# Ten tables looked up and sixteen gathered, in place of eleven and fifteen

## The chip, the cores and the metric

One core of one Trainium2 chip. The metric is the device time of one execution in microseconds (us), lower is better; of several runs the median is given. A profiled execution gives the trace. Engines in the trace: PE is TensorE's matmuls, PEld its weight loads, DVE is VectorE, ACT is ScalarE, POOL is GpSimd, SP is the queue that issues most transfers.

## The reference

A recommendation tower for a batch of 512, with 128 numbers for each feature:

```python
e = jnp.stack([tbl_0[ids[:, 0]], ..., tbl_25[ids[:, 25]]], axis=1)   # 26 rows per sample
sd = einsum('bfd,bd->bf', e, x); ss = einsum('bfd,bgd->bfg', e, e)   # x: dense features
h = concatenate([x, sd, ss upper triangle, x], axis=1)
h = maximum(h @ W_top1 + b_top1, 0); h = maximum(h @ W_top2 + b_top2, 0)
y = h @ W_top3
```

Seven tables have 1000 rows, ten have 1250, eight have 12500 and one has 125000.

## The kernel before, in words

The batch is cut into T = 4 tiles of 128 samples. Every sample has 27 vectors (26 table rows and the dense features), which the kernel brings into one tile ET: 128 partitions (the vector's elements) by 512 samples by 28 columns, one column per vector. They come there in two ways.

**Gathered tables** (15, all large ones and some of 1250 rows): POOL issues one indirect DMA for each table and batch tile, L265, 60 in all, tile by tile (`for t`, `for k`). The rows land with samples on partitions. PE turns them four at a time (`transposes(i)`, L550 to L562, i = 0 to 15; i // 4 is the batch tile), after waiting for the gathers of that batch of four (L555), and ACT copies the four to ET (`features(i)`). The dense features `xr` are loaded as rows too and are the fourth member of every fourth batch (`XS`, L556 to L560), so that batch has three gathers.

**Looked-up tables** (`PICKED`, the 11 smallest: j = 0 to 6 have 1000 rows, j = 7 to 10 have 1250): the whole table is loaded (`raw`), in 8 or 10 chunks of 128 rows. For every chunk a one-hot of 128 x 512 is made from the ids (DVE L468, or in two steps on ACT L353 and L358 for the chunks in `ACT_CHUNKS`), and two matmuls take the chunk's rows out: one with the table's high part `hi` (ACT L273), one with its low part `lo` (DVE L452), lines L509 and L513. In `look_up(j)` PE takes them in the order of the chunks. On DVE `one_hot(j)` makes eight one-hots for a table and places three `lo` parts between them (`SPACED`): two of table j, and the first of table j + 1; between the other one-hots it waits for the one before (L467). Results are gathered in pairs of tables (`GROUPS`) in PSUM, in three places in turn (`place(g)`: GP0, GP1, L), and `picked(g)` on ACT copies a pair to ET. The last table, j = 10, stands alone in its group. Its first 256 samples are looked up in phase one (half-width matmuls), the other 256 in `late(cs)`, between the first products (L670 to L677); `picked_late` copies them.

Phase one is `for j in range(NP)` on PE (L666 to L669): `look_up(j)`, then the transposes that `AFTER_TABLE` names after that table. Phase two is written out by hand (L670 to L724): `products(t, m)` (L564, the 27 x 27 Gram matrices, 64 small matmuls a call, four calls for a tile), DVE's `swap(t)` that orders the pairs, `pair_transposes`, `layer1`, `layer2`, and the remaining `transposes(8)` to `transposes(15)`. `products(t, 0)` waits for all columns of its tile (L567, L568). PE executes in order: what stands behind a wait waits too.

The SP queue loads table j + 4 when table j's `lo` parts are done, and ids likewise (`next_table`, `next_ids`, four buffers). Into this order are put `wd` and `xT` (after the loads for table NP - 3), `wp` and the bias (after NP - 2), and last `w2s`, `b2s`, `w3s`.

Below, T(i) is `transposes(i)`, gather n is the n-th gather of POOL counted from 1, and table j is counted from 0.

Of the kernel before, what the change touches and what calls it, by code (L numbers as in the profile page):

```python
# [4 lines left out]
P = 128  # L5
F = 26
NF = F + 1
SLOT = 32
T = 4
# [7 lines left out]
QB = 4  # L17
TABLE_ROWS = [12500, 1250, 125000, 12500, 1250, 1000, 12500, 1250, 1250, 12500, 12500, 1000, 1000, 1000,
              1250, 12500, 1250, 12500, 12500, 1250, 1000, 1250, 1250, 1250, 1000, 1000]
NP = 11  # L20


PICKED = sorted(range(F), key=lambda f: TABLE_ROWS[f])[:NP]
GATHERED = [f for f in range(F) if f not in PICKED]
NGA = len(GATHERED)
SLOTS = GATHERED + [F] + PICKED
CH = [-(-TABLE_ROWS[f] // P) for f in PICKED]
MAXCH = max(CH)
ACT_CHUNKS = ((), (0, 1), (6, 7), (3, 7), (6, 7), (3, 7), (6, 7), (4, 9), (4, 9), (4, 9), (4, 9))
SPACED = (0, 3, 4)  # L30
WARM = 26
BUF = 4
# [3 lines left out]
ROW_TILES = 2  # L36
H1, H2 = 512, 256

XS = NGA
NB = -(-(NGA + 1) // QB)  # L40

AFTER_TABLE = {1: (0,), 3: (1,), 4: (2,), 5: (3,), 7: (4,), 8: (5,), 9: (6,), 10: (7,)}

TURNS = [("rows", i) for i in range(10)] + [("pairs", 0), ("rows", 10), ("rows", 11), ("pairs", 1),
         ("rows", 12), ("rows", 13), ("pairs", 2), ("rows", 14), ("rows", 15), ("pairs", 3)]
# [2 lines left out]
def groups():  # L48

    out = []  # L50
    for j in range(NP):
        slot = NGA + 1 + j
        if out and slot % 2 == 1:
            out[-1].append(j)
        else:
            out.append([j])
    return out
# [2 lines left out]
GROUPS = groups()  # L60


def dlrm_kernel(nc, x, x_t, ids, ids_picked, tables, w_pairs, w_dense, b1, w2, b2, w3, out):


    fp32, fp32r, i32 = mybir.dt.float32, mybir.dt.float32r, mybir.dt.int32
# [2 lines left out]
    with ExitStack() as ctx:  # L69
        def sb(name, shape, dt=fp32):  # L70
            return ctx.enter_context(nc.sbuf_tensor(name, shape, dt))
# [4 lines left out]
        def sem(name):  # L76
            return ctx.enter_context(nc.semaphore(name))

        idx = sb("idx", [P, T, F], i32)
        rows = sb("rows", [P, ROW_TILES, NGA, P])  # L80
        xr = sb("xr", [P, T, P])
        idp = sb("idp", [P, BUF, T, P], i32)
        key = sb("key", [P, len(set(CH)), MAXCH])
        keyi = sb("keyi", [P, len(set(CH)), MAXCH], i32)
# [25 lines left out]
        GP = [ps(f"GP{i}", [P, SLOT, SLOT]) for i in range(2)]  # L110
        L = ps("L", [P, 2, 512])

        s_ids, s_x, s_xr, s_wp, s_wd, s_w2, s_bw = (sem(n) for n in ("s_ids", "s_x", "s_xr", "s_wp", "s_wd", "s_w2", "s_bw"))
        s_gath = [[sem(f"s_gath{t}_{n}") for n in range(NB)] for t in range(T)]
        s_zero = sem("s_zero")
        s_ident = sem("s_ident")
# [32 lines left out]

        def place(g):  # L150

            return flat(g % 3) if g % 3 < 2 else L[:, :, :].rearrange("p b n -> p (b n)")

        def bank_of(j):
            g = group_of(j)
# [11 lines left out]
        def last_turned(i):  # L167

            return TP[(turn("pairs", T - 1) + i) % 2][0:ZP, 0, :]

        def turn(kind, n):
            return TURNS.index((kind, n))

        def slots(n):

            return range(QB * n, min(QB * n + QB, NGA + 1))

        def used(j):

# [26 lines left out]
        @block.sync  # L206
        def _(sp):

            sp.dma_start(idx[:, :, :], ids.rearrange("(p t) f -> p t f", t=T)).then_inc(s_ids, 16)

            def next_table(j):

                sp.wait_ge(s_lo, LO_PARTS * (j - BUF + 1))
                load_table(sp, j)

            def next_ids(j):

                for e in range(2):
                    sp.wait_ge(s_hot[e], built(e, j - BUF, CH[j - BUF] - 1))
                load_ids(sp, j)  # L220

            load_ids(sp, 0)
            half = CH[0] // 2
            first = tables[PICKED[0]].rearrange("(p c) d -> p c d", p=P)
            sp.dma_start(raw[:, 0, 0:half, :], first[:, 0:half, :]).then_inc(s_raw[0][0], 16)
            sp.dma_start(raw[:, 0, half:CH[0], :], first[:, half:CH[0], :]).then_inc(s_half, 16)
            for j in range(1, BUF):
                load_table(sp, j)
                load_ids(sp, j)
            sp.dma_start(xr[:, :, :], x.rearrange("(p t) d -> p t d", t=T)).then_inc(s_xr, 16)  # L230
            next_ids(BUF)
            next_table(BUF)
            next_table(BUF + 1)
            for j in range(BUF + 2, NP):
                next_table(j)
                next_ids(j - 1)
                if j == NP - 3:
                    sp.dma_start(wd[:, :, :], w_dense.rearrange("a k n -> k a n")).then_inc(s_wd, 16)
                    sp.dma_start(xT[:, :, :], x_t).then_inc(s_x, 16)
                if j == NP - 2:  # L240
                    sp.dma_start(wp[0:ZP, :, :], w_pairs.rearrange("i k n -> k i n")).then_inc(s_wp, 16)
                    sp.dma_start(wp[ZP:ZP + 1, ZT - 1, :], b1.rearrange("(a n) -> a n", a=1)).then_inc(s_wp, 16)
            next_ids(NP - 1)
            sp.dma_start(w2s[:, :, :], w2.rearrange("(c k) n -> k c n", k=P)).then_inc(s_w2, 16)
            sp.dma_start(b2s[:, :], b2.rearrange("(a n) -> a n", a=1).to_broadcast([P, H2])).then_inc(s_bw, 16)
            sp.dma_start(w3s[:, :], w3.rearrange("n a -> a n").to_broadcast([P, H2])).then_inc(s_bw, 16)
            sp.wait_ge(s_y, T)
            sp.dma_start(out.rearrange("(p t) a -> p (t a)", t=T), y[:, :]).then_inc(s_out, 16)
            sp.wait_ge(s_out, 16)
# [21 lines left out]
        def _(act):  # L271
# [53 lines left out]
            def picked(g):  # L325

                js = GROUPS[g]
                first = NGA + 1 + js[0]
                act.wait_ge(s_used, used(js[-1] + 1))
                if g == len(GROUPS) - 1:  # L330
                    copy(ET[:, 0:NT // 2, first], place(g)[:, 0:NT // 2]).then_inc(s_pc, 1)
                    return
                copy(ET[:, :, first:first + len(js)],
                     place(g)[:, 0:512 * len(js)].rearrange("d (k n) -> d n k", k=len(js))).then_inc(s_pc, 1)

            def picked_late():

                act.wait_ge(s_late, 1)
                copy(ET[:, NT // 2:NT, NGA + NP], place(len(GROUPS) - 1)[:, 512:512 + NT // 2]).then_inc(s_pc, 1)

            def one_hot(j):

# [21 lines left out]
            for j in range(NP):  # L364
                if j + 2 < NP:
                    split_hi(j + 2)
                if 1 < j + 1 < NP:
                    one_hot(j + 1)
                if j >= 1:
                    for i in AFTER_TABLE.get(j - 1, ()):  # L370
                        features(i)
                    if j - 1 in [js[-1] for js in GROUPS]:
                        picked(group_of(j - 1))
# [124 lines left out]
        def _(pe):  # L498
# [34 lines left out]
            def late(cs):  # L533

                j = NP - 1
                half = place(len(GROUPS) - 1)[:, 512:512 + NT // 2]
                for c in cs:
                    moving = hot[:, (used(j) + c) % RING, NT // 2:NT]
                    nc.tensor.matmul(half, hi[:, j % SPLITS, c, :], moving, start=c == 0, stop=False)  # L539
                    last = nc.tensor.matmul(half, lo[:, j % SPLITS, c, :], moving, start=False, stop=c == CH[j] - 1)  # L540
                if cs[-1] == CH[j] - 1:
                    last.then_inc(s_late, 1)
# [7 lines left out]
            def transposes(i):  # L550

                t, n = i // NB, i % NB
                fs = slots(n)
                k = turn("rows", i)
                pe.wait_ge(s_gath[t][n], 16 * len([f for f in fs if f != XS]))  # L555
                if XS in fs and t == 0:  # L556
                    pe.wait_ge(s_xr, 16)
                evicted(k)
                for f in fs:
                    src = xr[:, t, :] if f == XS else rows[:, t % ROW_TILES, f, :]  # L560
                    last = nc.tensor.transpose(TP[k % 2][:, f - fs[0], :], src, ident[:, :])  # L561
                last.then_inc(s_tp, 1)  # L562

            def products(t, m):  # L564

                if m == 0:
                    pe.wait_ge(s_et, NB * (t + 1))  # L567
                    pe.wait_ge(s_pc, len(GROUPS) + t // 2)  # L568
                    if t >= 2:
                        pe.wait_ge(s_g, 4 * (t - 1))  # L570
                for r in range(8 * m, 8 * m + 8):
                    for q in range(P // SLOT):
                        e = ET[:, P * t + SLOT * q + r, 0:NF]
                        last = nc.tensor.matmul(GP[t % 2][SLOT * q:SLOT * q + NF, r, 0:NF], e, e, start=True, stop=True)  # L574
                if m == 3:
                    last.then_inc(s_gram, 1)
# [9 lines left out]
            def layer1(t, parts):  # L586

                if parts[0] == 0:
                    if t == 0:
                        pe.wait_ge(s_wds, 1)  # L590
                        pe.wait_ge(s_x, 16)
                        pe.wait_ge(s_wp, 32)
                        pe.wait_ge(s_pc, len(GROUPS))
                    else:
                        pe.wait_ge(s_h1, t)
                for part in parts:
# [41 lines left out]
            def layer2(t, cs=range(H1 // P)):  # L638

                if cs[0] == 0:  # L640
                    if t == 0:
                        pe.wait_ge(s_w2, 16)
                        pe.wait_ge(s_pc, len(GROUPS) + 1)
                    if t >= 1:
                        pe.wait_ge(s_h2, t)
                    if t == T - 1:
# [119 lines left out]
```

## Time and profile before

| what | us |
|---|---|
| median of 3 runs | 116.73 (115.69 to 119.47) |
| the profiled execution, its own time | 116.47 |
| its span, first to last instruction | 114.6 |
| outside the span | 1.9 |
| PE / DVE / ACT / POOL busy | 102.1 / 63.3 / 59.4 / 64.8 |

Times in rows are from the span's start. A timeline row has start, duration, engine, line, operation, output and input, count, and in brackets the idle time before it and what ended it. A matmul's duration is modelled and overlaps with the next, so its pace is read from the starts. The strips of the page cut the span into 40 slices of 2.86 us; a digit is the busy share in tenths.

### The profile page before, as it was taken

To read this page: it belongs to the slowest core of one execution; us is meant where nothing else is said; L and a number is where in the kernel's file an instruction comes from. 1 tells how busy PE (TensorE), PEld (TensorE's weight loads), DVE (VectorE), ACT (ScalarE), POOL (GpSimd) and SP (SyncE) were. 2 spreads that over 40 slices of the span, in tenths; PEclk is the share of its full clock that TensorE was granted. 3 is DMA by queue.
4 is the path that set the end of the run, shared out by engine and by line. 5 is a ranking of instruction groups with operands and counts; after the bars stand their busy time and mean duration, and the time that the engine had idled before them with its cause. 6 is when DMAs were issued, how large, how long until landed. Compare 5 with 4: busy or idle time off the path is not lost.

```text
span 114.6 us, 3552 instructions
## 1 busy us (share of the span) xinstructions
PE 102.1 (89%) x1508; PEld 82.0 (72%) x1508; DVE 63.3 (55%) x152; ACT 59.4 (52%) x89; POOL 64.8 (57%) x68
## 2 busy tenths in 40 slices
PE   4999799999999999899899776989869989996990
PEld 4986587876887665585678655988767879785960
DVE  3099999999999979999940080162000820009101
ACT  4049899999999997699930223022102243200310
POOL 3778778677777777787877767767740000000000
PEclk9999999999999999999999999999999999999999
DMA  1899998598799999731112212211220000000000
GB/s 57 226 345 389 388 387 281 164 350 243 174 357 335 262 277 294 258 97 52 46 46 73 53 46 56 69 47 46 63 57 6 6 3 0 6 6 0 6 0 1
DMA packets 7278, 15.95 MB, mean 139 GB/s; under 512 B 1726, under 2 KB 2494, under 8 KB 7262
## 3 DMA queue, kind: packets, MB, share of 16 engines
q1 hardware_dynamic: 5342, 11.79, 31.6%
q0 software_dynamic: 1920, 3.94, 12.6%
q8 instruction: 12, 0.20, 0.7%
q14 instruction: 4, 0.03, 0.1%
HBM read 15.72 MB, written 0.00 MB: 137 GB/s over the span
## 4 chain that ended last, share of the span: by engine, by line
PE 73%; DVE 6%; DMA 6%; ACT 5%; issue 5%; SPq 2%; DVEq 0%; ACTq 0%
PE GP L509 13%; PE GP L513 11%; PE GP L574 10%; PE L L603 8%; PE L L652 7%; PE TP L561 6%; DMA idp<-in_ids_picked 6%; PE L L509 4%; PE L L513 4%; DVE hot L468 3%; PE L L598 3%; PE GP L633 2%; PE L L539 2%; DVE lo L452 2%; ACT dist L353 1%
## 5 line engine op out<-in xcount | busy, mean ns | idle before, releaser
L265 POOL DMA_INDIRECT rows<-in_tbl,idx x60 | 64.0, 1066 | 19.1 <-issue 18.0
L468 DVE TENSOR_SCALAR hot<-idp,key 128x512 fp32r<-128x512 int32 x76 | 36.6, 498 | 7.1 <-DMA idp<-in_ids_picked 4.3
L509 PE MATMUL GP<-hot,hi 128*128 128x512 f32 x70 | 28.2, 419 | 1.5 <-ACT hot L358 0.6
L513 PE MATMUL GP<-hot,lo 128*128 128x512 f32 x70 | 26.4, 393 | 0.0
L408 DVE STREAM_TRANSPOSE G<-GP 128x672 f32<-128x672 f32 (+3 forms) x16 | 7.1, 484 | 32.6 <-PE GP L574 32.6
L509 PEld LDWEIGHTS GP<-hot,hi 128*128 128x128 f32 x70 | 13.0, 187 | 9.5 <-DVE hot L468 2.5
L452 DVE TENSOR_TENSOR lo<-raw,hi 128x384 fp32r<-128x384 f32 (+2 forms) x33 | 17.5, 538 | 0.0
L273 ACT ACTIVATE hi<-raw 128x1024 fp32r<-128x1024 f32 (+2 forms) x12 | 12.8, 1064 | 7.0 <-DMA raw<-in_tbl 7.0
L574 PE MATMUL GP<-ET 128*27 128x27 f32 x1024 | 12.8, 192 | 2.8 <-issue 2.8
L574 PEld LDWEIGHTS GP<-ET 128*27 128x27 f32 x1024 | 10.6, 104 | 5.8 <-issue 4.2
L353 ACT ACTIVATE dist<-idp,key 128x512 f32<-128x512 int32 x20 | 14.5, 724 | 0.5
L273 ACT ACTIVATE ET<-TP 128x512 f32<-128x512 f32 x16 | 9.4, 594 | 10.1 <-PE TP L561 10.1
L513 PEld LDWEIGHTS GP<-hot,lo 128*128 128x128 f32 x70 | 13.0, 188 | 2.1 <-DVE lo L452 0.2
L358 ACT ACTIVATE hot<-dist 128x512 fp32r<-128x512 f32 x20 | 12.7, 634 | 0.6
L603 PE MATMUL L<-zT,wp 117*128 117x128 f32 (+1 forms) x72 | 10.2, 277 | 1.0 <-ACT zT L273 1.0
L509 PE MATMUL L<-hot,hi 128*128 128x512 f32 (+1 forms) x26 | 9.8, 384 | 0.6 <-DVE hot L468 0.4
L603 PEld LDWEIGHTS L<-zT,wp 117*128 117x128 f32 (+1 forms) x72 | 9.0, 191 | 1.4 <-ACT zT L273 1.4
L561 PE MATMUL TP<-ident,rows 128*128 128x128 f32 x60 | 9.3, 275 | 0.0
L513 PE MATMUL L<-hot,lo 128*128 128x512 f32 (+1 forms) x26 | 8.9, 350 | 0.0
L305 ACT ACTIVATE h1T<-L 128x512 f32<-128x512 f32 x3 | 1.8, 598 | 13.6 <-PE L L603 13.6
L652 PE MATMUL L<-w2s,h1T 128*128 128x256 f32 x32 | 8.1, 390 | 0.5 <-ACT h1T L305 0.5
L561 PEld LDWEIGHTS TP<-ident,rows 128*128 128x128 f32 x60 | 7.2, 141 | 1.3
(52 smaller groups left out, 84.6 us busy)
## 6 DMA issues: line engine op xcount, KB each, us to landing
raw<-in_tbl SPq DMA_DIRECT2D x6, 512.0 KB, 6.7
idp<-in_ids_picked SPq DMA_DIRECT2D x11, 256.0 KB, 7.9
raw<-in_tbl SPq DMA_DIRECT2D x4, 640.0 KB, 7.0
rows<-in_tbl,idx POOLq DMA_INDIRECT x60, 5.2
wp<-in_w_pairs SPq DMA_DIRECT2D x1, 702.0 KB
raw<-in_tbl SPq DMA_DIRECT2D x2, 256.0 KB, 5.0
wd<-in_w_dense SPq DMA_DIRECT2D x1, 512.0 KB, 8.3
w2s<-in_W_top SPq DMA_DIRECT2D x1, 512.0 KB, 13.8
```

The costliest lines, as they stand in the source:

```text
L265: pool.indirect_dma_start(out=rows[:, t % ROW_TILES, k, :], out_offset=None, in_=tables[f], in_offset=bass.IndirectOffsetOnAxis(ap=idx[:, ...
L273: return nc.scalar.activation(dst, src, ACT.Copy)
L353: nc.scalar.activation(dist[:, :], idp[:, j % BUF, :, :].rearrange("k t p -> k (t p)"), ACT.Abs, bias=key[:, kind(j), c:c + 1], scale=-1.0 ...
L358: nc.scalar.activation(hot[:, q % RING, :], dist[:, :], ACT.Relu, bias=1.0, scale=-1.0).then_inc(s_hot[0], 1)
L452: nc.vector.tensor_tensor(lo[:, j % SPLITS, a:b, :], raw[:, j % BUF, a:b, :], hi[:, j % SPLITS, a:b, :].bitcast(fp32), ALU.subtract).then_ ...
L468: nc.vector.tensor_scalar(hot[:, q % RING, :], row, key[:, kind(j), c:c + 1], None, ALU.is_equal).then_inc(s_hot[1], 1)
L509: nc.tensor.matmul(bank_of(j)[:, 0:n], hi[:, b, c, :], hot[:, (used(j) + c) % RING, 0:n], start=c == 0, stop=False)
L513: nc.tensor.matmul(bank_of(j)[:, 0:n], lo[:, b, c, :], hot[:, (used(j) + c) % RING, 0:n], start=False, stop=c == CH[j] - 1).then_inc(s_use ...
L561: last = nc.tensor.transpose(TP[k % 2][:, f - fs[0], :], src, ident[:, :])
L574: last = nc.tensor.matmul(GP[t % 2][SLOT * q:SLOT * q + NF, r, 0:NF], e, e, start=True, stop=True)
L603: last = nc.tensor.matmul(L[:, 0, n:n + P], wp[0:k, i, n:n + P], zT[0:k, t % 2, i, :], start=False, stop=i == ZT - 1)
L652: last = nc.tensor.matmul(L[:, 1, 0:H2], h1T[:, t % 2, c, :], w2s[:, c, :], start=c == 0 and t < T - 1, stop=c == H1 // P - 1)
```

## The change

One table (j = 10, 1250 rows) goes from the looked-up to the gathered: NP 11 to 10, gathers 60 to 64. The dense features no longer come as rows: `xr` and its load are gone, every batch of four is four gathers, and ACT copies `xT` (already needed for layer 1, now loaded where `xr` was) into ET's last column (`dense`). T(4) to T(7) stand after tables 6, 7, 8, 9 in place of 7, 8, 9, 10. The last group is now a pair (8, 9), of which table 9 has its second half looked up late, in another PSUM bank; `picked_late` is two copies, and some waits on `s_pc` count them. The load of `xT` behind `wd` is gone; `wd` and `wp` now follow the loads of tables 7 and 8 in place of 8 and 9.

```diff
-NP = 11
+NP = 10
-SLOTS = GATHERED + [F] + PICKED
+SLOTS = GATHERED + PICKED + [F]
-AFTER_TABLE = {1: (0,), 3: (1,), 4: (2,), 5: (3,), 7: (4,), 8: (5,), 9: (6,), 10: (7,)}
+AFTER_TABLE = {1: (0,), 3: (1,), 4: (2,), 5: (3,), 6: (4,), 7: (5,), 8: (6,), 9: (7,)}
...
-            return flat(g % 3) if g % 3 < 2 else L[:, :, :].rearrange("p b n -> p (b n)")
+            k = (g + 3 - len(GROUPS) % 3) % 3
+            return flat(k) if k < 2 else L[:, :, :].rearrange("p b n -> p (b n)")
...
+        def late_bank():
+
+            return flat(1)[:, 512:512 + NT // 2]
...
-            sp.dma_start(xr[:, :, :], x.rearrange("(p t) d -> p t d", t=T)).then_inc(s_xr, 16)
+            sp.dma_start(xT[:, :, :], x_t).then_inc(s_x, 16)
...
                     sp.dma_start(wd[:, :, :], w_dense.rearrange("a k n -> k a n")).then_inc(s_wd, 16)
-                    sp.dma_start(xT[:, :, :], x_t).then_inc(s_x, 16)
...
-                copy(ET[:, :, first:first + len(js)],
-                     place(g)[:, 0:512 * len(js)].rearrange("d (k n) -> d n k", k=len(js))).then_inc(s_pc, 1)
+                both = place(g).rearrange("d (k n) -> d n k", k=2)
+                copy(ET[:, 0:n, first:first + 2], both[:, 0:n, :]).then_inc(s_pc, 1)
...
-                copy(ET[:, NT // 2:NT, NGA + NP], place(len(GROUPS) - 1)[:, 512:512 + NT // 2]).then_inc(s_pc, 1)
+                copy(ET[:, NT // 2:NT, NGA + NP - 1], late_bank()).then_inc(s_pc, 1)
+                copy(ET[:, NT // 2:NT, NGA + NP - 2], place(len(GROUPS) - 1)[:, NT // 2:NT]).then_inc(s_pc, 1)
+
+            def dense():
+
+                act.wait_ge(s_x, 16)
+                copy(ET[:, :, NF - 1], xT[:, :, :].rearrange("d t p -> d (t p)")).then_inc(s_xe, 1)
...
+                    if j == 4:
+                        dense()
...
-                half = place(len(GROUPS) - 1)[:, 512:512 + NT // 2]
+                half = late_bank()
+                if cs[0] == 0:
+                    pe.wait_ge(s_pc, len(GROUPS) - 1)
...
-                pe.wait_ge(s_gath[t][n], 16 * len([f for f in fs if f != XS]))
-                if XS in fs and t == 0:
-                    pe.wait_ge(s_xr, 16)
+                pe.wait_ge(s_gath[t][n], 16 * QB)
...
-                    pe.wait_ge(s_pc, len(GROUPS) + t // 2)
+                    pe.wait_ge(s_pc, len(GROUPS) + (0, 1, 2, 2)[t])
+                    if t == 0:
+                        pe.wait_ge(s_xe, 1)
```

## Rows read from the trace of the kernel before

**Rows 1.** The page's strips in 40 slices, tenths busy; PEclk is the granted clock.

```profile
PE   4999799999999999899899776989869989996990
...
DVE  3099999999999979999940080162000820009101
...
POOL 3778778677777777787877767767740000000000
PEclk9999999999999999999999999999999999999999
DMA  1899998598799999731112212211220000000000
```

**Rows 2.** Timeline of DVE: idle before table 8, starts of tables 9 and 10, end.

```profile
41.57 0.48 DVE L468 TENSOR_SCALAR hot<-idp,key 128x512 fp32r<-128x512 int32 x1 [0.64 <-DMA idp<-in_ids_picked]
...
47.47 0.54 DVE L468 TENSOR_SCALAR hot<-idp,key 128x512 fp32r<-128x512 int32 x1
...
53.03 0.48 DVE L468 TENSOR_SCALAR hot<-idp,key 128x512 fp32r<-128x512 int32 x1
...
58.06 0.68 DVE L487 TENSOR_TENSOR wds<-wd 128x512 f32<-128x512 f32 x1
```

**Rows 3.** Timeline of PE, phase one: table 7, T(4), T(7), first products.

```profile
36.76 0.39 PE L509 MATMUL GP<-hot,hi 128*128 128x512 f32 x1
36.98 0.39 PE L513 MATMUL GP<-hot,lo 128*128 128x512 f32 x1
...
42.01 0.60 PE L561 MATMUL TP<-ident,rows 128*128 128x128 f32 x4
...
58.78 0.49 PE L561 MATMUL TP<-ident,rows 128*128 128x128 f32 x3
...
60.01 0.86 PE L574 MATMUL GP<-ET 128*27 128x27 f32 x64
```

**Rows 4.** Timeline of PE, phase two: T(15) and the products behind it.

```profile
95.92 0.49 PE L561 MATMUL TP<-ident,rows 128*128 128x128 f32 x3
...
97.34 0.74 PE L574 MATMUL GP<-ET 128*27 128x27 f32 x64
```

**Rows 5.** Timeline of POOL: gathers 1, 20, 24, 40 and 60, of 60.

```profile
2.81 1.10 POOL L265 DMA_INDIRECT rows<-in_tbl,idx  x1 [1.16 <-DMA idx<-in_ids]
...
31.13 1.26 POOL L265 DMA_INDIRECT rows<-in_tbl,idx  x1 [0.30 <-issue]
...
36.68 0.94 POOL L265 DMA_INDIRECT rows<-in_tbl,idx  x1 [0.30 <-issue]
...
58.67 0.94 POOL L265 DMA_INDIRECT rows<-in_tbl,idx  x1 [0.30 <-issue]
...
83.83 0.94 POOL L265 DMA_INDIRECT rows<-in_tbl,idx  x1 [0.30 <-issue]
```

**Rows 6.** DMA issues, last number us to landing: gathers 20, 24, and 70 to 80 us.

```profile
rows<-in_tbl,idx POOLq DMA_INDIRECT x1, 7.2
...
rows<-in_tbl,idx POOLq DMA_INDIRECT x1, 7.8
...
rows<-in_tbl,idx POOLq DMA_INDIRECT x9, 2.6
```

**Rows 7.** DMA issues of SP at 30.03 (ids 8) and 33.73 us (table 10).

```profile
idp<-in_ids_picked SPq DMA_DIRECT2D x1, 256.0 KB, 11.5
...
raw<-in_tbl SPq DMA_DIRECT2D x1, 640.0 KB, 13.1
```

**Rows 8.** Timeline of SP: when table 9's load is issued.

```profile
29.60 0.33 SPq L198 DMA_DIRECT2D raw<-in_tbl  x1
```

**Rows 9.** Timeline of ACT: table 10's high part, the late copy, T(8)'s copy.

```profile
46.82 1.28 ACT L273 ACTIVATE hi<-raw 128x1280 fp32r<-128x1280 f32 x1 [1.48 <-DMA raw<-in_tbl]
...
65.29 0.66 ACT L273 ACTIVATE ET<-L 128x256 f32<-128x256 f32 x1 [5.23 <-PE L L540]
66.55 0.60 ACT L273 ACTIVATE ET<-TP 128x512 f32<-128x512 f32 x1 [0.59 <-PE TP L561]
```

More of the change, by code:

```diff
@@ L25 @@
 NGA = len(GATHERED)
-SLOTS = GATHERED + [F] + PICKED
+SLOTS = GATHERED + PICKED + [F]
 CH = [-(-TABLE_ROWS[f] // P) for f in PICKED]
 MAXCH = max(CH)
-ACT_CHUNKS = ((), (0, 1), (6, 7), (3, 7), (6, 7), (3, 7), (6, 7), (4, 9), (4, 9), (4, 9), (4, 9))
+ACT_CHUNKS = ((), (0, 1), (6, 7), (3, 7), (6, 7), (3, 7), (6, 7), (4, 9), (4, 9), (4, 9))
 SPACED = (0, 3, 4)
@@ L37 @@
 H1, H2 = 512, 256
-XS = NGA
-NB = -(-(NGA + 1) // QB)
-AFTER_TABLE = {1: (0,), 3: (1,), 4: (2,), 5: (3,), 7: (4,), 8: (5,), 9: (6,), 10: (7,)}
+NB = NGA // QB
+AFTER_TABLE = {1: (0,), 3: (1,), 4: (2,), 5: (3,), 6: (4,), 7: (5,), 8: (6,), 9: (7,)}
 TURNS = [("rows", i) for i in range(10)] + [("pairs", 0), ("rows", 10), ("rows", 11), ("pairs", 1),
@@ L51, in groups @@
     for j in range(NP):
-        slot = NGA + 1 + j
+        slot = NGA + j
         if out and slot % 2 == 1:
@@ L60, with dlrm_kernel @@
 GROUPS = groups()
-def dlrm_kernel(nc, x, x_t, ids, ids_picked, tables, w_pairs, w_dense, b1, w2, b2, w3, out):
+def dlrm_kernel(nc, x_t, ids, ids_picked, tables, w_pairs, w_dense, b1, w2, b2, w3, out):
     fp32, fp32r, i32 = mybir.dt.float32, mybir.dt.float32r, mybir.dt.int32
@@ L80, in dlrm_kernel @@
         rows = sb("rows", [P, ROW_TILES, NGA, P])
-        xr = sb("xr", [P, T, P])
         idp = sb("idp", [P, BUF, T, P], i32)
@@ L111, in dlrm_kernel @@
         L = ps("L", [P, 2, 512])
-        s_ids, s_x, s_xr, s_wp, s_wd, s_w2, s_bw = (sem(n) for n in ("s_ids", "s_x", "s_xr", "s_wp", "s_wd", "s_w2", "s_bw"))
+        s_ids, s_x, s_xe, s_wp, s_wd, s_w2, s_bw = (sem(n) for n in ("s_ids", "s_x", "s_xe", "s_wp", "s_wd", "s_w2", "s_bw"))
         s_gath = [[sem(f"s_gath{t}_{n}") for n in range(NB)] for t in range(T)]
@@ L174, in slots @@
         def slots(n):
-            return range(QB * n, min(QB * n + QB, NGA + 1))
+            return range(QB * n, QB * n + QB)
         def used(j):
@@ L327, in picked @@
                 js = GROUPS[g]
-                first = NGA + 1 + js[0]
+                first = NGA + js[0]
+                n = NT if g < len(GROUPS) - 1 else NT // 2
                 act.wait_ge(s_used, used(js[-1] + 1))
-                if g == len(GROUPS) - 1:
-                    copy(ET[:, 0:NT // 2, first], place(g)[:, 0:NT // 2]).then_inc(s_pc, 1)
-                    return
-                copy(ET[:, :, first:first + len(js)],
-                     place(g)[:, 0:512 * len(js)].rearrange("d (k n) -> d n k", k=len(js))).then_inc(s_pc, 1)
+                both = place(g).rearrange("d (k n) -> d n k", k=2)
+                copy(ET[:, 0:n, first:first + 2], both[:, 0:n, :]).then_inc(s_pc, 1)
             def picked_late():
                 act.wait_ge(s_late, 1)
-                copy(ET[:, NT // 2:NT, NGA + NP], place(len(GROUPS) - 1)[:, 512:512 + NT // 2]).then_inc(s_pc, 1)
+                copy(ET[:, NT // 2:NT, NGA + NP - 1], late_bank()).then_inc(s_pc, 1)
[3 more added lines that the diff above has]
+                copy(ET[:, :, NF - 1], xT[:, :, :].rearrange("d t p -> d (t p)")).then_inc(s_xe, 1)
             def one_hot(j):
@@ L554, in transposes @@
                 k = turn("rows", i)
-                pe.wait_ge(s_gath[t][n], 16 * len([f for f in fs if f != XS]))
-                if XS in fs and t == 0:
-                    pe.wait_ge(s_xr, 16)
+                pe.wait_ge(s_gath[t][n], 16 * QB)
                 evicted(k)
                 for f in fs:
-                    src = xr[:, t, :] if f == XS else rows[:, t % ROW_TILES, f, :]
-                    last = nc.tensor.transpose(TP[k % 2][:, f - fs[0], :], src, ident[:, :])
+                    last = nc.tensor.transpose(TP[k % 2][:, f - fs[0], :], rows[:, t % ROW_TILES, f, :], ident[:, :])
                 last.then_inc(s_tp, 1)
@@ L592, in layer1 @@
                         pe.wait_ge(s_wp, 32)
-                        pe.wait_ge(s_pc, len(GROUPS))
+                        pe.wait_ge(s_pc, len(GROUPS) + 2)
                     else:
@@ L642, in layer2 @@
                         pe.wait_ge(s_w2, 16)
-                        pe.wait_ge(s_pc, len(GROUPS) + 1)
+                        pe.wait_ge(s_pc, len(GROUPS) + 2)
                     if t >= 1:
@@ L749 @@
     arrays["w_dense"] = np.ascontiguousarray(np.stack([w1[0:P], w1[-P:]]))
-    x = arrays["r_dense_features"]
+    x = arrays.pop("r_dense_features")
     arrays["x_t"] = np.ascontiguousarray(x.reshape(P, T, P).transpose(2, 1, 0))
@@ L761 @@
     out = nc.dram_tensor("out_0", (batch, 1), mb.dt.float32, kind="ExternalOutput").ap()
-    dlrm_kernel(nc, ap["r_dense_features"], ap["x_t"], ap["ids"], ap["ids_picked"], [ap[f"tbl_{f}"] for f in range(F)],
+    dlrm_kernel(nc, ap["x_t"], ap["ids"], ap["ids_picked"], [ap[f"tbl_{f}"] for f in range(F)],
                 ap["w_pairs"], ap["w_dense"], ap["b_top1"], ap["W_top2"], ap["b_top2"], ap["W_top3"], out)
```

## The prediction

> **What bounds the kernel now.** I read the page's strips first. PE is near nine tenths busy throughout, but DVE shows the same nines over the first 20 slices and little after them, and POOL runs evenly until slice 30 [rows 1]. So there are two stages: phase one, to about 58 us, where PE and DVE are both full, and phase two, where PE alone leads and POOL still gathers beside it. Which of the two leads phase one shows in their timelines. DVE works without a gap worth the name except 0.64 us before table 8's one-hots [rows 2]. It needs 53.03 - 47.47 = 5.56 us for table 9 and 58.06 - 53.03 = 5.03 us for table 10, whose turn lacks the next table's first low part [rows 2]. PE issues a full-width matmul every 0.22 to 0.23 us (36.76 to 36.98), 4.6 us for the 20 of a 10-chunk table, yet table 7 took 36.76 to 42.01, 5.25 us [rows 3]: it was held up between the matmuls. So DVE sets the pace of the 10-chunk tables, and PE follows its last one-hot: DVE is through at 58.06, PE turns T(7) at 58.78 and starts the products at 60.01 [rows 2, 3].
>
> The second stream to look at is POOL. Gathers 1 to 40 start at 2.81 to 58.67, 55.86 / 39 = 1.43 us apart; gathers 40 to 60 at 58.67 to 83.83, 25.16 / 20 = 1.26 us apart [rows 5]. It never stops for anything but issue. The last gather lands 2.6 us after its start [rows 6], at 86.4, while T(15), its reader, is at 95.92 [rows 4]. There are 9.5 us of cover, so POOL costs nothing today.
>
> **The change, part by part.**
>
> *One table less on DVE.* Up to table 8 the work is that of before. Table 9 becomes the last and has the shape that table 10 had: eight one-hots, two low parts, half-width matmuls, the other half late. DVE's turn of 5.56 us is what drops out: its end goes from 58.06 to 47.47 + 5.03 = 52.50 [rows 2]. What PE loses (20 full matmuls, 4.6 us, and stalls) lies beside that and isn't added. If everything behind follows, T(7) goes to 53.2, the products to 54.45 and T(15) to 90.36: 5.56 us less.
>
> *Four gathers more on POOL.* Nothing there shrinks. At 1.26 us each they move the last start from 83.83 to 88.87. Against that, gathers are 0.17 us closer together outside phase one, and phase one is 5.56 us shorter: 5.56 / 1.43 x 0.17 = 0.66 us back, so 88.2 to 88.9. With 2.6 us to land, T(15) can't start before 90.8 to 91.5 [rows 5, 6]. PE would be there at 90.36. So the cover of 9.5 us is used up, and a new wait of 0.4 to 1.1 us stands at T(15). Behind it on PE stand the last part of layer 1 and the products of tile 3, which need T(15)'s columns; in the trace before, 1.42 us from T(15) to the products is filled by work behind T(15) [rows 4], so the wait goes to the end in full. I take the faster end, since the shorter stage is certain, with a little for the wake-up: T(15) at 90.9, 5.0 us earlier than 95.92. T(14) needs gather 60, landed at 86.4, and is free.
>
> *T(4) to T(7) one table earlier.* T(4) now follows table 6, at 36.76 [rows 3], and needs gather 20: started at 31.13, landed 7.2 us later, at 38.3 [rows 5, 6]. PE waits 1.6 us, and table 7 with it. T(5) needs gather 24, at 36.68 + 7.8 = 44.5. PE would otherwise be there at 38.3 + 0.4 + 4.6 = 43.3 and waits 1.2 us more. This is hidden: PE isn't what ends the phase. From 44.5 it needs 0.4 for T(5), 4.6 for table 8, 0.4 for T(6) and 2.3 for table 9 at half width (half the columns, put at half the price), to 52.2, while DVE's last one-hot keeps it to 53.2. There is 1.0 us to spare; the one-hots' ring of 14 is not filled by so short a delay. The cost is 0; without that cover it would be up to 2.8.
>
> *Transfers.* The table, its ids and one 256 KB load go: 1.15 MB. `wd` comes one table earlier, into a stretch where the DMA strip falls to 5 and 8 (slices 7 and 8), and `wp` stands ahead of table 9, where `wd` and `xT` stood: 702 KB for 768. Before, ids 8 landed 11.5 us after their issue and cost DVE the 0.64 us; table 10 behind `wp` took 13.1 [rows 2, 7]. Table 9 is issued at 29.60 as before [rows 8]. Bounds: the 0.64 goes (DVE ends at 51.9), or ids 8 need 13.3 us like what came behind `wp`: 1.8 us late. I take no change, the middle, as the bytes ahead are nearly the same.
>
> *ACT.* The dense copy is one of 128x512, 0.60 us by the nearest row, at a time when ACT has no idle. Bounds 0 and 0.6. I take 0: ACT's slack shows later, where it waited 1.48 us for table 10's load, which now goes with 3 to 4 us of other work. The second late copy costs some 0.66 us after 65.95 and fits the idle of 0.59 before T(8)'s copy to within 0.1 [rows 9]. The new wait of tile 1's products is for the first late copy, which ends before T(8) is done. The wait in `late` is for a pair copied long before.
>
> *Sum.* Phase one gives 5.56, T(15) takes 0.56 back: 5.0. The span of 114.6 becomes 109.6 and the profiled execution's 116.47 becomes 111.5; the median of the runs stands 0.26 above that one, so 111.7.
>
> *A rule against it.* The granted clock is 1.00 (the strip's nines, 2.4 GHz) in every slice before [rows 1], with PE never long without work. The Trainium skill's page "TensorE: Matmul & The Clock Gate" (part 1, the HAM clock gate) says that an idle TensorE falls back to half its clock, and gets it back only some time after it works again. By that rule the new waits at T(4) and T(5) could cost more than their length; no run here shows it. By the row alone the sum is 111.7; with the rule taken at its worst it is the third rival.
>
> **The rivals.**
>
> 1. *T(15) doesn't wait.* POOL gathers a little faster, or lands sooner, and the 0.64 us of DVE goes too. Then phase one alone counts: 5.56 to 6.2 less, 110.5 to 111.2. For it: the spread of 0.7 us in the last gather's start. Against: it needs gather 64 landed by 90.4, which is below both ends of my estimate.
> 2. *DVE starves for table 9 or ids 8.* `wp` and the rest of the queue stand ahead of them; if ids 8 land at 43.3 in place of 41.5, phase one gives 5.56 - 1.8 = 3.8 us, T(15) is at 92.1 and no longer waits for gathers: 112.9. For it: 13.1 us behind `wp` [rows 7]. Against: 1.15 MB less and a gap filled earlier.
> 3. *The clock halves at T(5).* Table 8's matmuls take 9.2 us for 4.6; less the 1.0 us to spare, PE is 3.6 us late, and 2.0 us of gain are left: 114.7, which is within 2%.
> 4. *Slower: gathers land so late that PE stands at T(5).* One mechanism: gather 24 lands at X, PE ends phase one at X + 7.7. Up to X = 45.5 it is free; from X = 51.1, 14.4 us after its start, the whole gain is gone, and at 18 us the kernel is 3.6 us slower: 120.3. For it: transfers of SP took 13.1 in that stretch [rows 7]. Against: the gathers there took 7.2 and 7.8 [rows 6], and the load of the queue falls.
>
> **How the numbers follow.** My forecast (T(15) waits, 111.1 to 112.4) has 0.55, rival 1 0.17, rival 2 0.17, rival 3 0.04, other ways that leave no clear gain 0.04, rival 4 0.03. A measurement of this kernel tells about 2% (2.3 us) from no change. Faster by more than that are the forecast and the first two rivals: 0.89; same 0.04 + 0.04 = 0.08; slower 0.03. The range reaches over rival 1 at the bottom (110.4), and at the top past rival 2 with room for the spread of the runs (114.0).
>
> **What would show it.** Right: DVE's last one-hot ends near 52.5; 64 gathers, the last one started near 88.2 to 88.9; PE idle before T(15) for 0.4 to 1.1 us with T(15) near 91; short idle pieces at T(4) and T(5), with PE still waiting for one-hots in table 9. Wrong: a DVE idle of over 1 us waiting for ids or a high part; T(15) reached after gather 64 has landed; clock below 1.00 in any slice; idle at T(5) of 3 us or more.

## The result, and the profile after

The changed kernel's median is 110.75 us over 4 runs (110.67 to 111.27) against 116.21 us for the kernel before; the ratio is 0.9591, with a 95% interval of 0.9539 to 0.9643. Some executions of either kernel take over 1.5% longer than its fastest; ratios leave these out, medians do not. The kernel is faster, and 0.95 us below the forecast of 111.7 us. The profiled execution took 110.69 us, with a span of 108.4 us: 6.2 us less span, 5.8 us less time, since 2.3 us now lie outside the span in place of 1.9.

The page's strips, as in [rows 1]:

```profile
PE   4989899999999799998998954988999989996991
DVE  3099999999999998999400710533000910009201
POOL 3788787887877777777777777677777640000000
PEclk9999999999999999999999999999999999999999
```

A slice is now 2.71 us. DVE's nines end after slice 19, at about 52 us. POOL is still as even as before, but it now runs into slice 33, at 88 us, in place of slice 30: the gathers reach closer to the end of the kernel, as the sum had it. The granted clock stays at 1.00.

DVE and PE at the end of phase one, against [rows 2, 3] (timeline rows):

```profile
50.21 2.14 DVE L476 TENSOR_SCALAR hot<-idp,key 128x512 fp32r<-128x512 int32 x4
52.27 0.69 DVE L495 TENSOR_TENSOR wds<-wd 128x512 f32<-128x512 f32 x1
```

```profile
38.18 0.66 PE L568 MATMUL TP<-ident,rows 128*128 128x128 f32 x4 [0.73 <-DMA rows<-in_tbl,idx]
...
43.25 0.60 PE L568 MATMUL TP<-ident,rows 128*128 128x128 f32 x4
...
52.98 0.60 PE L568 MATMUL TP<-ident,rows 128*128 128x128 f32 x4
54.22 0.96 PE L583 MATMUL GP<-ET 128*27 128x27 f32 x64
```

DVE ends at 52.27 in place of 58.06, and T(7) stands 0.71 us behind it, as before (58.78 - 58.06 = 0.72): PE still follows DVE. T(4) waits for its gathers, T(5) doesn't.

Phase two, against [rows 4, 5] (PE, then POOL's gathers 20, 40, 60 and 64):

```profile
63.44 0.67 PE L583 MATMUL GP<-ET 128*27 128x27 f32 x56 [1.17 <-issue]
...
67.22 0.72 PE L612 MATMUL L<-zT,wp 117*128 117x128 f32 x5 [1.37 <-issue]
...
90.41 0.60 PE L568 MATMUL TP<-ident,rows 128*128 128x128 f32 x4
```

```profile
30.15 1.00 POOL L267 DMA_INDIRECT rows<-in_tbl,idx  x1 [0.30 <-issue]
...
56.80 0.94 POOL L267 DMA_INDIRECT rows<-in_tbl,idx  x1 [0.30 <-issue]
...
81.76 0.95 POOL L267 DMA_INDIRECT rows<-in_tbl,idx  x1 [0.30 <-issue]
...
86.75 1.11 POOL L267 DMA_INDIRECT rows<-in_tbl,idx  x1 [0.30 <-issue]
```

Landings, against [rows 6] (DMA issues, last number us to landing: gather 64, then the store of the output):

```profile
rows<-in_tbl,idx POOLq DMA_INDIRECT x1, 2.8
...
out<-y SPq DMA_DIRECT2D x1, 2.0 KB, 1.4
```

The last score on DVE and the landing of the output's store, before; then the score after:

```profile
111.64 0.42 DVE L440 SCALAR_TENSOR_TENSOR h2w<-L,w3s 128x256 f32<-128x256 f32 x1 [5.09 <-PE L L652]
```

```profile
out<-y SPq DMA_DIRECT2D x1, 2.0 KB, 2.1
```

```profile
106.13 0.42 DVE L448 SCALAR_TENSOR_TENSOR h2w<-L,w3s 128x256 f32<-128x256 f32 x1 [5.09 <-PE L L661]
```

Gather 64 has landed at 86.75 + 2.8 = 89.55, and T(15) starts at 90.41, 5.51 us earlier than at 95.92 [rows 4], without a wait. From T(15) to the last score nothing changed: DVE's last score starts 15.72 us after it in both traces (106.13 - 90.41 and 111.64 - 95.92). The remaining 0.7 us of span is the output's store, which landed in 2.1 us before. So the span's 6.2 us are 5.5 at T(15) and 0.7 at the store.

### The profile page after: what moved, and what is told of

The parts are those of the page before. It is cut to its first block, busy times and chain, and to the rows that moved or that the text cites. A ratio compares the mean times of both kernels' runs of the same rounds, so it can differ in the third digit from the quotient of the medians.

```text
span 108.4 us, 3483 instructions
## 1 busy us (share of the span) xinstructions
PE 96.3 (89%) x1488; PEld 79.0 (73%) x1488; DVE 58.3 (54%) x141; ACT 56.0 (52%) x85; POOL 66.7 (62%) x72
## 4 chain that ended last, share of the span: by engine, by line
PE 51%; POOL 20%; issue 10%; DMA 9%; DVE 5%; ACT 3%; DVEq 0%; ACTq 0%
POOL rows L267 20%; PE GP L583 11%; PE L L612 8%; DMA rows<-in_tbl,idx 7%; PE L L661 7%; PE TP L568 5%; PE L L607 3%; DVE hot L476 3%; PE L L517 3%; PE L L521 2%; PE GP L517 2%; PE GP L521 2%; PE GP L642 2%; DMA idx<-in_ids 2%; PE GP L549 2%
## 5 line engine op out<-in xcount | busy, mean ns | idle before, releaser
L267 POOL DMA_INDIRECT rows<-in_tbl,idx x64 | 65.8, 1029 | 20.4 <-issue 19.2
L476 DVE TENSOR_SCALAR hot<-idp,key 128x512 fp32r<-128x512 int32 x68 | 32.9, 501 | 6.3 <-DMA idp<-in_ids_picked 3.8
L517 PE MATMUL GP<-hot,hi 128*128 128x512 f32 x50 | 19.7, 415 | 1.1 <-DVE hot L476 0.4
L521 PE MATMUL GP<-hot,lo 128*128 128x512 f32 x50 | 18.6, 394 | 0.0
L460 DVE TENSOR_TENSOR lo<-raw,hi 128x384 fp32r<-128x384 f32 (+2 forms) x30 | 15.7, 533 | 0.0
L517 PE MATMUL L<-hot,hi 128*128 128x512 f32 (+1 forms) x36 | 13.8, 387 | 0.7 <-DVE hot L476 0.4
L517 PEld LDWEIGHTS GP<-hot,hi 128*128 128x128 f32 x50 | 9.3, 188 | 5.2 <-ACT hot L364 1.2
L521 PE MATMUL L<-hot,lo 128*128 128x512 f32 (+1 forms) x36 | 12.8, 360 | 0.0
L521 PEld LDWEIGHTS GP<-hot,lo 128*128 128x128 f32 x50 | 9.3, 188 | 1.9 <-DVE lo L460 0.2
L517 PEld LDWEIGHTS L<-hot,hi 128*128 128x128 f32 x36 | 6.8, 188 | 3.3 <-DVE hot L476 1.3
```

The lines of the kernel that those rows point to most:

```text
L267: pool.indirect_dma_start(out=rows[:, t % ROW_TILES, k, :], out_offset=None, in_=tables[f], in_offset=bass.IndirectOffsetOnAxis(ap=idx[:, ...
L460: nc.vector.tensor_tensor(lo[:, j % SPLITS, a:b, :], raw[:, j % BUF, a:b, :], hi[:, j % SPLITS, a:b, :].bitcast(fp32), ALU.subtract).then_ ...
L476: nc.vector.tensor_scalar(hot[:, q % RING, :], row, key[:, kind(j), c:c + 1], None, ALU.is_equal).then_inc(s_hot[1], 1)
L517: nc.tensor.matmul(bank_of(j)[:, 0:n], hi[:, b, c, :], hot[:, (used(j) + c) % RING, 0:n], start=c == 0, stop=False)
L521: nc.tensor.matmul(bank_of(j)[:, 0:n], lo[:, b, c, :], hot[:, (used(j) + c) % RING, 0:n], start=False, stop=c == CH[j] - 1).then_inc(s_use ...
```

## The experiments

Ratios are to the kernel before, which ran on the same chip beside each group. The first group: the changed kernel 0.9421 (0.9326 to 0.9517), so differences below about 1% aren't told apart by ratios; there the traces say more.

**The changed kernel again** (no edit).

> The changed kernel once more, for what one execution's trace may differ from another's. Theory A (phase one, paced by DVE, decides; T(15) does not wait): DVE ends near 52.3 us, T(15) near 90.4, time 110.7. Theory B (the gather stream is what limits, and stood early by luck in the first profile): the last gather starts over 1 us later than 86.75 and T(15) waits for it, time over 111.

The four executions took 110.35 to 113.03 us, and the trace is of the one of 110.35:

```profile
41.86 0.49 DVE L476 TENSOR_SCALAR hot<-idp,key 128x512 fp32r<-128x512 int32 x1 [0.17 <-DMA idp<-in_ids_picked]
...
52.82 0.68 DVE L495 TENSOR_TENSOR wds<-wd 128x512 f32<-128x512 f32 x1
...
87.56 0.94 POOL L267 DMA_INDIRECT rows<-in_tbl,idx  x1 [0.30 <-issue]
...
90.02 0.66 PE L568 MATMUL TP<-ident,rows 128*128 128x128 f32 x4 [0.15 <-DMA rows<-in_tbl,idx]
```

Between the two theories: DVE ends 0.5 us later than in the first trace, the last gather starts 0.8 us later, and T(15) does wait for it, by 0.15 us, though it stands earlier. PE came sooner since it went from T(7) to T(15), the wait left out, in 36.3 us in place of 37.4: its issue gaps in phase two (idle time that the profile puts down to nothing it shows) sum to 1.6 us here (two of 0.78) and to 3.3 us in the first trace.

**Four more one-hots on DVE**, written to a spare tile, ahead of table 9's.

```diff
...
+                    if j == NP - 1 and made == 0:
+                        for n in range(4):
+                            nc.vector.tensor_scalar(spare[:, :], row, key[:, kind(j), c:c + 1], None,
+                                                    ALU.is_equal).then_inc(s_spare, 1)
+                            dve.wait_ge(s_spare, n + 1)
```

> Four more one-hots on DVE ahead of those of table 9, into a spare tile, each waited for as the others are: 4 x 0.55 = 2.2 us of DVE. Theory A (DVE paces the end of phase one): all of it comes out at the end, 110.7 + 2.2 = 112.9, T(15) no longer anywhere near its gathers. Rival (PE's 20 matmuls were the gain, DVE has cover): under 0.5 us more, at most 111.2.

Ratio 0.9607 (0.9513 to 0.97), 0.0186 above the changed kernel's, which is 2.2 us of the 117.75 us of before, though the two intervals just meet. The span is 110.7 us against 108.1 and 108.4 in the two traces so far. The trace:

```profile
46.85 2.46 DVE L478 TENSOR_SCALAR spare<-idp,key 128x512 fp32r<-128x512 int32 x4
...
54.38 0.68 DVE L502 TENSOR_TENSOR wds<-wd 128x512 f32<-128x512 f32 x1
```

```profile
55.11 0.60 PE L575 MATMUL TP<-ident,rows 128*128 128x128 f32 x4
```

T(7) is 0.73 us behind DVE's end, as before. DVE's time at the end of phase one goes into the total as theory A had it: 2.2 us by the ratios, 2.3 and 2.6 us by the spans.

**Ten and twenty more transposes on PE**, ahead of T(5), which overwrites them.

```diff
                 evicted(k)
+                if i == 5:
+                    for _ in range(10):
+                        nc.tensor.transpose(TP[k % 2][:, 0, :], ident[:, :], ident[:, :])
```

> Ten more transposes of the identity on PE before T(5), overwritten by T(5): 10 x 0.11 = 1.1 us of PE in the middle of phase one. Theory A (PE follows DVE's last one-hot and has over 1 us of slack in table 9): no more than 0.2 us, 110.7 to 110.9, and PE's waits for one-hots in table 9 shrink by about 1.1. Rival (PE paces): 1.1 us more, 111.8.

Ratio 0.9392 (0.9321 to 0.9463), not above the changed kernel's. In the trace T(7) is again 0.72 us behind DVE:

```profile
51.79 0.68 DVE L495 TENSOR_TENSOR wds<-wd 128x512 f32<-128x512 f32 x1
```

```profile
52.51 0.60 PE L571 MATMUL TP<-ident,rows 128*128 128x128 f32 x4
...
90.21 0.66 PE L571 MATMUL TP<-ident,rows 128*128 128x128 f32 x4 [1.43 <-DMA rows<-in_tbl,idx]
```

PE's two waits for one-hots in table 9 (0.18 and 0.20 us in the first trace of the changed kernel, not the 1.1 that was expected) are gone. The rest of PE's slack shows as matmuls that start later, not as idle time: from T(6) to T(7) PE took 4.71 us in that trace and 3.70 here. T(7) didn't move away from DVE's end, so 1.1 us of PE work in phase one is free, and phase one is DVE's. The last row is the other finding: with issue gaps of only 1.2 us, T(15) waits 1.43 us for its gathers. With twenty:

> Twenty more transposes before T(5) in place of ten: 2.2 us of PE. Ten of them left T(7) 0.72 us behind the end of DVE's last one-hot, as without them. Theory (PE has slack in table 9, which the ten used up without passing it): PE now arrives late, T(7) is 0.8 to 1.9 us behind DVE's end in place of 0.72, and PE has no wait for one-hots left in table 9. Rival (PE has no part in the end of phase one at all): 0.72 again.

```profile
52.12 0.68 DVE L495 TENSOR_TENSOR wds<-wd 128x512 f32<-128x512 f32 x1
```

```profile
53.81 0.60 PE L571 MATMUL TP<-ident,rows 128*128 128x128 f32 x4
```

T(7) is 1.69 us behind DVE's end in place of 0.72: PE has passed its slack. From T(6) to T(7) it took 2.82 us, so the ten had not used the slack up: 0.9 us of it (3.70 - 2.82) was left. The ratio of 0.9526 (0.941 to 0.9643) does not show that 1 us beside the changed kernel's 0.959 (0.9471 to 0.971) of that group.

**Three more gathers**, into a spare tile, ahead of batch tile 3.

```diff
...
             for t in range(T):
+                if t == T - 1:
+                    for n in range(3):
+                        pool.indirect_dma_start(
+                            out=spare[:, n, :], out_offset=None, in_=tables[GATHERED[n]],
+                            in_offset=bass.IndirectOffsetOnAxis(ap=idx[:, t, GATHERED[n]:GATHERED[n] + 1], axis=0),
+                        ).then_inc(s_spare, 16)
```

> Three more gathers into a spare tile before those of batch tile 3: 3 x 1.25 = 3.75 us of POOL. Theory A (T(15) has 0.9 us of cover: gather 64 lands at 89.6, T(15) is at 90.4): the last gather starts near 90.5 and lands near 93.2, T(15) waits 2.9 us, time 110.7 + 2.9 = 113.6; T(14) waits too, for gather 60. Theory B (it is already limited by the gathers): 3.75 more, 114.4. Rival C (transposes are not on the path): 110.7.

Ratio 0.9741 (0.967 to 0.9811), 0.032 above the changed kernel's: 3.8 us. That is nearest to theory B's 3.75, but the two intervals leave 1.8 to 5.7 us, so theory A's 2.9 isn't excluded; rival C is. PE in the trace, then the last gather, then PE's busy time and granted clock by stretch:

```profile
86.43 0.93 PE L621 MATMUL L<-zT,wp 117*128 117x128 f32 x6 [0.42 <-ACT zT L284]
88.53 0.98 PE L577 MATMUL TP<-ident,rows 128*128 128x128 f32 x4 [1.17 <-DMA rows<-in_tbl,idx]
...
89.74 1.48 PE L621 MATMUL L<-zT,wp 117*128 117x128 f32 x6
...
93.48 0.66 PE L577 MATMUL TP<-ident,rows 128*128 128x128 f32 x4 [0.87 <-DMA rows<-in_tbl,idx]
```

```profile
91.03 0.94 POOL L276 DMA_INDIRECT rows<-in_tbl,idx  x1 [0.30 <-issue]
```

```profile
80.00:86.00 6.00, 5.99 (x157) 1.00 0.21 54
86.00:90.00 4.00, 2.42 (x15) 0.84 0.17 49
90.00:95.00 5.00, 4.13 (x30) 0.79 0.15 39
95.00:112.00 17.00, 13.26 (x318) 1.00 0.01 2
```

Against the second trace of the changed kernel, where T(15) already waited 0.15 us, T(15) moved from 90.02 to 93.48, 3.46 us, and the last gather's start from 87.56 to 91.03, 3.47 us. Against the first, where T(15) had 0.86 us to spare, it moved by 3.07 us, near theory A. So the gathers hold T(15) here, and how much of their delay shows depends on the execution that it is set against. The clock rows are a second reading: PE was busy for 2.42 of the 4 us to 90, and the granted clock has means of 0.84 and 0.79 in two stretches, that is 1.2 GHz for a part of each (by the microsecond it is 0.50 from 89 to 92 us). Six matmuls of layer 1 take 1.48 us where 0.83 is usual. That lies inside the wait for gather 64 (91.03 + 2.4 us) and costs nothing itself.

**The kernel before again.**

> The kernel before once more. Theory A on the gather stream (its early lead in the changed kernel, 1.0 us by gather 20, is a matter of the single execution): the start of gather 60 differs from 83.83 us by up to 1 us. Rival (a property of the kernel before): the start of gathers 20 and 60 is within 0.2 us of 31.13 and 83.83. DVE's idle before table 8's one-hots is 0.64 us again if it belongs to the kernel, near 0 if to the execution.

```profile
42.42 0.49 DVE L468 TENSOR_SCALAR hot<-idp,key 128x512 fp32r<-128x512 int32 x1 [0.74 <-DMA idp<-in_ids_picked]
...
58.91 0.69 DVE L487 TENSOR_TENSOR wds<-wd 128x512 f32<-128x512 f32 x1
```

```profile
30.60 1.00 POOL L265 DMA_INDIRECT rows<-in_tbl,idx  x1 [0.31 <-issue]
...
83.23 0.94 POOL L265 DMA_INDIRECT rows<-in_tbl,idx  x1 [0.30 <-issue]
```

The gathers differ by 0.5 and 0.6 us between two executions of one kernel, and DVE's end by 0.85 us. So part of the lead of the first trace after was the execution's. DVE's idle for ids 8 comes again, 0.74 us.

**The dense copy made twice.**

```diff
+                copy(ET[:, :, NF], xT[:, :, :].rearrange("d t p -> d (t p)"))
                 copy(ET[:, :, NF - 1], xT[:, :, :].rearrange("d t p -> d (t p)")).then_inc(s_xe, 1)
```

> ACT's copy of the dense features is made twice (once more into the 28th column of ET, which nothing reads): 1.24 us more of ACT in phase one. Theory (ACT has slack; the 1.24 us that the copy took, double what was put down, is hidden): no more than 0.2 us, 110.7 to 110.9. Rival (ACT's one-hots for chunks 4 and 9 are close to the path): 0.5 to 1.2 us more, up to 111.9.

Ratio 0.9682 (0.9571 to 0.9794), with T(4) later (next) at 0.9541 (0.9484 to 0.9599) in the same group: about 1.6 us more, but the intervals overlap. The trace, of an execution of 113.85 us, shows one effect:

```profile
30.45 2.29 ACT L275 ACTIVATE ET<-xT 128x512 f32<-128x512 f32 x2
```

```profile
35.38 0.56 DVE L461 TENSOR_TENSOR lo<-raw,hi 128x384 fp32r<-128x384 f32 x1 [0.58 <-ACT hi L275]
```

DVE waits 0.58 us for table 7's high part, a wait that the changed kernel doesn't have. So in this trace ACT's slack was enough for one copy and not for two, against the theory. It does little to the end of phase one: DVE ends at 53.00, against 51.96 to 52.82 in three traces of the changed kernel. That the 1.6 us come from the copy isn't shown; the issue gaps in that one trace sum to 5.4 us.

**T(4) to T(7) after tables 7, 8, 8, 9.**

```diff
-AFTER_TABLE = {1: (0,), 3: (1,), 4: (2,), 5: (3,), 6: (4,), 7: (5,), 8: (6,), 9: (7,)}
+AFTER_TABLE = {1: (0,), 3: (1,), 4: (2,), 5: (3,), 7: (4,), 8: (5, 6), 9: (7,)}
```

> T(4), T(5), T(6), T(7) after tables 7, 8, 8, 9 in place of 6, 7, 8, 9: nobody waits for gathers 20 and 24 any more. Theory (PE's 0.7 us wait at T(4) is hidden under DVE): within 0.3 us of 110.7, with PE waiting longer for one-hots in table 9 instead. Rival (the wait at T(4) is paid): 0.7 us less, 110.0.

Median 110.95 us; T(4) is at 42.04 and waits for nothing, T(7) is 0.72 us behind DVE's end, and T(15) waits again (DVE, then PE):

```profile
52.60 0.68 DVE L495 TENSOR_TENSOR wds<-wd 128x512 f32<-128x512 f32 x1
```

```profile
53.32 0.60 PE L568 MATMUL TP<-ident,rows 128*128 128x128 f32 x4
...
90.94 0.65 PE L568 MATMUL TP<-ident,rows 128*128 128x128 f32 x4 [0.22 <-DMA rows<-in_tbl,idx]
```

By the trace the wait at T(4) costs nothing: without it T(7) stands no nearer to DVE's end. The ratio doesn't settle it; 0.9541 beside the changed kernel's 0.9591, from another group, leaves room for the rival's 0.7 us.

**Three of table 9's one-hots on ACT** (`(4, 7, 9)` for its `(4, 9)`), tried twice.

> Of table 9's ten one-hots ACT makes three (chunks 4, 7, 9) in place of two, DVE seven in place of eight. Theory (DVE paces the end of phase one and one one-hot with its wait is 0.55 us of it; ACT idles from 51.6 to 53.2): 0.4 to 0.55 us less, 110.2 to 110.3, unless the cover of 0.9 us at T(15) runs out, which it does not. Rival (PE or ACT takes over): 110.7 or more.

> Table 9 with three one-hots on ACT and seven on DVE, timed in more rounds beside the changed kernel. Theory (T(15) is held by two chains): phase one ends up to 0.5 us earlier, but T(15) can gain only what its gathers allow, under 0.4 us: a ratio to the changed kernel of 0.996 to 1.000, not to be told from 1. Rival (phase one alone decides): 0.5 us less, 0.995 or below.

DVE ended at 52.11 and 52.20 us, with 0.32 and 0.45 us of idle for ids 8 before. The ratios were 0.958 (0.946 to 0.9699) and 0.9549 (0.9438 to 0.966), the second beside 0.959 of the changed kernel: no gain that can be told, and not the 110.2 to 110.3 us that the first run was to show (its median is 111.66). Against the changed kernel the second is 0.9549 / 0.959 = 0.9957, between theory (0.996 to 1.000) and rival (0.995 or less); the intervals leave both open.

**The changed kernel a third time, and T(15) behind layer 1.**

> The changed kernel once more, beside the next three on the same chip. Theory now: two chains reach T(15) at nearly the same time, PE's (with 1.2 to 5.4 us of issue gaps in phase two, which differ between executions) and the gathers'. So T(15) lies between 90.0 and 90.9 us in the trace: where the gaps sum to under 2 us it waits for gathers by up to 1.4 us, where they sum to over 3 us it does not wait.

```profile
40.99 0.49 DVE L476 TENSOR_SCALAR hot<-idp,key 128x512 fp32r<-128x512 int32 x1 [0.24 <-DMA idp<-in_ids_picked]
```

```profile
39.04 0.66 PE L568 MATMUL TP<-ident,rows 128*128 128x128 f32 x4 [1.80 <-DMA rows<-in_tbl,idx]
...
90.53 0.66 PE L568 MATMUL TP<-ident,rows 128*128 128x128 f32 x4 [0.54 <-DMA rows<-in_tbl,idx]
```

Issue gaps of 2.7 us (0.78, 1.32, 0.57) and a wait of 0.54: between the two cases, as expected. The gaps alone don't decide, though: with T(4) later they were 3.2 us, and T(15) waited 0.22, for a last gather that started at 88.40. T(4) waited 1.80 us, and the clock strip stayed at nines.

```diff
-            transposes(15)
             layer1(2, range(3, 4))
+            transposes(15)
```

> T(15) behind the last part of layer 1 of tile 2 in place of ahead of it: 0.9 us of PE work lies ahead of the wait for gathers 61 to 64, and ACT's copy of T(15)'s columns, 0.6 us, has nothing beside it any more. Theory (two chains meet at T(15)): where T(15) waited 1 us or more this gains some 0.3 to 0.8 us, where it did not wait it loses 0.6: on the median within 0.5 us of the changed kernel. Rival (T(15) never waits): 0.6 us slower in every run.

Ratio 0.9561 (0.944 to 0.9682), the same as the changed kernel's. In its trace, of an execution of 112.34 us, the gaps were 4.0 us, T(15) came at 92.10 without a wait, and the products behind it wait for ACT's copy of its columns:

```profile
92.10 0.60 PE L568 MATMUL TP<-ident,rows 128*128 128x128 f32 x4
...
93.39 0.74 PE L583 MATMUL GP<-ET 128*27 128x27 f32 x64 [0.69 <-ACT ET L275]
```

No version was shown to beat the changed kernel.

## Why the prediction was right, point by point

- **DVE's turn.** Right; the four added one-hots show that DVE's time sets the end of phase one, and the added transposes show that PE has slack there. DVE was put at 52.50 with bounds down to 51.9; three traces of the changed kernel have 52.27, 52.82 and 51.96. Against 58.06 and 58.91 of two traces before that is 6.1 us on the means (58.49 - 52.35), and the turn alone was 5.56. The rest is the idle for ids 8, 0.64 and 0.74 before, none, 0.17 and 0.24 after: the bound in which the idle goes was the nearer one, not the middle that was taken.
- **PE's waits at T(4) and T(5).** Right that they are hidden. T(4) was put at 38.3 and came at 38.2 to 39.0; its wait was 0.65 to 1.80 us for 1.6. The wait of 1.2 us at T(5) didn't come in any of three traces: gather 24 took 5.9 us to land in the first and not 7.8, and had landed at 41.4 and not 44.5. PE's 1.0 us to spare was 1.9 in the first trace (4.71 us from T(6) to T(7), less the 2.82 with twenty more transposes) and 0.7 in the third, where T(4) waited longest.
- **The wait at T(15).** Right in its mechanism in two traces of three, with the last gather put too late in all. Its start was put at 88.2 to 88.9 us and came at 86.75, 87.56 and 87.88. Gather 20 starts at 30.15 to 30.98 in these traces and at 30.60 and 31.13 in the two before, a spread that the working had no room for; and from gather 20 to 60 the change took 0.9 us off (51.6 to 51.9 us in place of 52.6 and 52.7), where 0.66 was put down. The wait, put at 0.4 to 1.1, was 0, 0.15 and 0.54 us. PE's own arrival, put at 90.36, was 90.41, 89.87 and 89.99; T(15) was put at 90.9 and came at 90.0 to 90.5. That the gathers can hold it is shown by the three added ones, which moved it by 3.1 to 3.5 us.
- **What the working did not have.** PE's issue gaps in phase two. They stood in the trace before (0.65, 0.82, 0.88 and 0.88 us among them) and were taken to stay. They sum to between 1.2 and 5.4 us in the traces here, and whether PE or the gathers come last at T(15) follows from them and from the last gather's start together. The output's store took 1.4 us in every trace of the changed kernel and 2.1 and 2.4 in those before, and the time outside the span grew by 0.4 us; neither was foreseen, and their causes weren't tried. So part of the nearness of the total is luck: 5.0 us were put down, and the 5.8 measured are 5.5 at T(15) and 0.7 at the store, less 0.4 outside the span.
- **The dense copy.** Mis-sized: 1.24 us in place of 0.60, since its row was of a copy that writes four columns side by side. The late copy of one column, 256 elements in 0.66 us [rows 9], was the nearer row and gives 1.3. The Trainium skill's page "SBUF — State Buffer" (Door 1, the DMA port swizzle) says that accesses that leave a 16-byte line each time pay a penalty. The trace agrees: 2.4 ns an element by single columns, 1.2 by fours. The one copy made DVE wait in none of three traces; a second one did, by 0.58 us.
- **The rivals.** That T(15) doesn't wait was true of one trace in three, and that one belongs to the result: the median of 110.75 us lies in this rival's band (110.5 to 111.2) and below the forecast's own (111.1 to 112.4). The range covered both, and the runs don't tell the two apart by their times. DVE didn't starve: 0.24 us at most. The halved clock did not come in the traces of the changed kernel, where PE waited up to 1.80 us at T(4). But four of its executions without a trace have a mean granted clock below 1.00 (0.984 at 111.27, 112.50 and 111.91 us, 0.969 at 113.03 us); so have executions of the kernel before, down to 0.985 at 118.25 us. Where in them it fell isn't recorded, nor what it cost. With three more gathers it came around the waits at T(14) and T(15). That agrees with the Trainium skill's page "TensorE: Matmul & The Clock Gate" (part 1): the clock falls when the engine has been short of work, and comes back later. The rival's place isn't borne out by a trace, its mechanism is real. No gather came near the 14.4 us that a slower kernel needed; gather 20 took 8.0 us to land in the first trace.

## What to carry to other kernels

When work is moved from a full engine to one with cover, work out the moved stream's last item as a time of its own and set it against the time at which its reader will come after the change: here 9.5 us of cover became 0.9 us or none. Three more gathers moved the reader by 3.1 to 3.5 us, so four for the next table, 5.0 us at 1.25 each, would take back most of the 5.56 us that a table gives; that is an estimate and wasn't tried. Read which of two full engines leads from the constant distance between their ends (0.72 us here), and confirm it by adding work to each in turn. For the price of a copy take a row with the same write pattern, not just the same number of elements.

## What the runs showed of the hardware that was not expected

PE's idle time put down to issue, in the stretch with the 64 small matmuls of `products`, differs between executions of one kernel: 3.3, 1.6 and 2.7 us in three traces. A packet of instructions of 0.02 MB falls into the 1.1 us before the gap that ends at 63.44 (DMA queues in 61.0 to 62.1 us of the changed kernel: packets, MB, share of 16 engines):

```profile
q8 instruction: 1, 0.02, 5.3%
```

The Trainium skill's page "Runtime: NRT & Kernel Launch" (instruction fetch mechanics) says that instructions arrive in blocks of 16 KiB and that crossing a block is mostly hidden. The packet's size, as far as it is rounded in the row, agrees; that the gaps are such crossings, not hidden, is argued from the times and wasn't tried. Against it, eleven such packets came in this trace and only three gaps of 0.4 us or more.
